# A 16-tile gated cross-attention kernel: one quantisation product moved from VectorE to GpSimd, and four engines' orders of work rearranged

## The chip, the cores and the metric

The kernel runs on one core of one Trainium2 chip. The time is device microseconds (us) of that core for one whole execution. Engines are named as in the profile: PE (TensorE, with PEld for its weight loads), DVE (VectorE), ACT (ScalarE), POOL (GpSimd) and SP (SyncE, which here only issues transfers).

## What is computed

Two layers, each with cross-attention and a feed-forward part, act on x of shape 16 x 128 x 1024. The change lies in the part before the last feed-forward, and in it above all in the first layer's quantised feed-forward. Cut to what matters:

```python
x = x + tanh(g_xattn[0]) * L0_xattn(ctx, ctx, layernorm(x))      # 128x128 scores per tile
x = x + tanh(g_ffn[0]) * L0_ffn(layernorm(x), ...)               # quantised, below
x = x + tanh(g_xattn[1]) * L1_xattn(layernorm(x), ctx, ...)      # 8 heads, windows of 16
x = x + tanh(g_ffn[1]) * L1_ffn(layernorm(x), ...)               # the second phase

def _dynamic_quant(x, inv_smooth):
    xs = x.astype(jnp.float32) * inv_smooth
    scale = jnp.maximum(jnp.max(jnp.abs(xs), axis=-1, keepdims=True) / QMAX, 1e-08)
    q = jnp.clip(jnp.round(xs / scale), -QMAX, QMAX)
    return (q, scale)
# L0_ffn
inter = jax.nn.silu(gate_out) * up_out
inter = jnp.clip(inter, -SWIGLU_LIMIT, SWIGLU_LIMIT).astype(jnp.bfloat16)
qi, si = _dynamic_quant(inter, inv_inter)
out = _quant_gemm(qi, si, w_down, s_wdown)
```

## The kernel before

A tile is 128 tokens by 1024 channels, and there are 16. After a short set-up (weights are loaded and cast, constants are filled), the **first phase** runs 20 steps, 0 to 19, each written out by hand per engine in a function `step`. In step i five stages work on five tiles: A on tile i (first attention), B on i-1 (normalise, quantise, gate and up products), D on i-2 (inner activations, down product, then k and q of the second attention), C on i-3 (windowed attention, in four units u = 0 to 3 of 256 positions) and E on i-4 (what is left of unit 3, and the output product). Steps 4 to 15 have all five stages. Every engine executes its own list in the written order; semaphores hold an instruction until what it needs is there. The **second phase**, dense bf16 products, starts when the first has ended.

The names that matter:

- DVE ends a step with `sig` (L792, the gated product) and begins the next with `inter` (L700, clipped to bf16), `xsi` (L703, `inter` times `inv_inter`), its absolute maximum (L705), the scale and its reciprocal (L708, L711). ACT then rounds `xsi` (L558) and DVE makes `qi` from it (L724), which PE transposes (L814) for the down product (L928).
- Each unit of C has on PE `windows` (L858, V for the windows), `scores` (L842, L845) and `values` (L876, L881); on DVE `subtract_max` (L661 maximum, L665 subtraction), `turn_probs` (L675) and `divide` (L683, L685, L691); on ACT `copy_v` (L509) and `exponential` (L521). SP spreads V into `vbd` by 7 transfers a unit (`place_v`), and `values` waits for them.
- POOL multiplies `xb` by the two smoothing rows (`xsg`, `xsu`, L448), adds the residual `x2` (L453), does small statistics for stage A (`mean_a` L420, `deviation_a` L424 to L430) and for two layer norms (`rstd`, L413, L415), masks k by heads into `kz` in two halves of four instructions each (`masks`, L433, L435: `kz0` columns 0 to 527, `kz1` the rest), and makes the product `uact` (L471) that `sig` waits for.
- ACT has `sum_a` (L489) and `square_a` (L494) for stage A, `copy_q` (L540) for the transposed `qg` and `qu`, and the copy of k into `kp` (L599). `mean_a` waits for `sum_a`, `deviation_a` for `square_a`.

## Time and profile before

| | us |
|---|---|
| median of 3 runs | 1543.29 |
| lowest, highest | 1542.85, 1546.66 |
| the profiled execution, by its own time | 1543.37 |
| its span, first to last instruction | 1541.6 |
| set-up, until the first phase works | about 49 |
| first phase | until about 654 |
| second phase | from about 654 |
| busy: PE, DVE, ACT, POOL | 1391.8, 746.9, 567.4, 332.1 |

The profiled execution lies 0.08 us above the median, and 1.8 us of its time are outside the span. Shares of the whole span mix two phases: PE carries the second, so the first has to be read for itself, one step at a time. In the timelines below a line gives start, duration, engine, line, what is written and read, and in brackets how long the engine had been idle and who ended that.

### The profile page before, as it was taken

To read this page: it belongs to the slowest core of one execution; us is meant where nothing else is said; L and a number is where in the kernel's file an instruction comes from. 1 tells how busy PE (TensorE), PEld (TensorE's weight loads), DVE (VectorE), ACT (ScalarE), POOL (GpSimd) and SP (SyncE) were. 2 spreads that over 40 slices of the span, in tenths; PEclk is the share of its full clock that TensorE was granted. 3 is DMA by queue.
4 is the path that set the end of the run, shared out by engine and by line. 5 is a ranking of instruction groups with operands and counts; after the bars stand their busy time and mean duration, and the time that the engine had idled before them with its cause. 6 is when DMAs were issued, how large, how long until landed. Compare 5 with 4: busy or idle time off the path is not lost. (4 is left out here: it accounts for less than half of the span.)

```text
span 1541.6 us, 33180 instructions
## 1 busy us (share of the span) xinstructions
PE 1391.8 (90%) x14308; PEld 930.9 (60%) x14386; DVE 746.9 (48%) x1342; ACT 567.4 (37%) x823; POOL 332.1 (22%) x434
## 2 busy tenths in 40 slices
PE   6567888888888887679999999999999999999997
PEld 3335555555555554456676676676667766766764
DVE  2257888888888897554441231311411411412303
ACT  0366766776676663245411111121112111111110
POOL 2235544445554443121200000000000000000000
PEclk9789999999999999879999999999999999999999
DMA  9422444444444335166420020020100200200100
GB/s 349 149 102 77 141 124 136 120 126 119 131 144 125 94 85 158 55 218 210 167 83 1 1 83 1 15 69 1 55 29 1 83 1 1 83 1 1 55 1 28
DMA packets 77658, 131.87 MB, mean 86 GB/s; under 512 B 10696, under 2 KB 44232, under 8 KB 77512
## 3 DMA queue, kind: packets, MB, share of 16 engines
q1 hardware_dynamic: 71824, 116.52, 23.8%
q10 hardware_dynamic: 5688, 13.22, 2.3%
q8 instruction: 114, 1.87, 0.5%
q14 instruction: 32, 0.26, 0.1%
HBM read 93.01 MB, written 18.87 MB: 73 GB/s over the span
## 5 line engine op out<-in xcount | busy, mean ns | idle before, releaser
L1220 DVE TENSOR_TENSOR hT<-h,hT 128x512 bf16<-128x512 f32 x80 | 56.3, 704 | 458.4 <-ACT hT L1146 457.6
L1387 PE MATMUL yb<-down_hi,hT 128*128 128x512 bf16 x985 | 231.7, 379 | 2.0
L1167 ACT ACTIVATE h<-ub 128x512 f32<-128x512 f32 x64 | 38.2, 596 | 420.7 <-PE ub L1368 420.7
L1387 PEld LDWEIGHTS yb<-down_hi,hT 128*128 128x128 bf16 x1024 | 100.2, 98 | 110.9
L1368 PE MATMUL ub<-xT_hi,up_hi 128*128 128x256 bf16 x1024 | 132.7, 273 | 0.3 <-DVE h L1285 0.3
L1368 PE MATMUL ub<-xT_lo,up_hi 128*128 128x256 bf16 x1024 | 132.7, 273 | 0.0
L1368 PE MATMUL ub<-xT_hi,up_lo 128*128 128x256 bf16 x1024 | 132.7, 273 | 0.0
L1387 PE MATMUL yb<-down_lo,hT 128*128 128x512 bf16 x512 | 121.0, 379 | 0.0
L1368 PEld LDWEIGHTS ub<-xT_hi,up_hi 128*128 128x128 bf16 x1024 | 100.1, 98 | 17.2 <-issue 0.5
L1368 PEld LDWEIGHTS ub<-xT_hi,up_lo 128*128 128x128 bf16 x1024 | 100.2, 98 | 11.6
L1368 PEld LDWEIGHTS ub<-xT_lo,up_hi 128*128 128x128 bf16 x1024 | 100.2, 98 | 11.6
L1122 POOL TENSOR_TENSOR st<-st,neg_half 128x1 f32<-128x1 f32 x16 | 23.4, 1462 | 375.8 <-DVE st L1197 375.8
L1107 POOL TENSOR_TENSOR st<-st,neg_half 128x1 f32<-128x1 f32 x16 | 8.8, 550 | 381.0 <-DVE st L1197 381.0
L435 POOL TENSOR_SCALAR kz<-kp,headmask 128x528 f32<-128x528 f32 (+1 forms) x128 | 87.3, 702 | 0.0
L1387 PEld LDWEIGHTS yb<-down_lo,hT 128*128 128x128 bf16 x512 | 50.1, 98 | 60.4
L876 PE MATMUL pvbank<-vbd,probsT 128*32 128x136 f32 x1024 | 55.7, 288 | 24.8 <-DVE probsT L675 15.3
L521 ACT ACTIVATE probs<-shifted 128x376 f32<-128x376 f32 x128 | 59.0, 509 | 32.0 <-DVE shifted L665 30.8
L1213 DVE TENSOR_TENSOR xT_lo<-xbank,xT_hi 128x512 bf16<-128x512 f32 x32 | 22.1, 690 | 97.4 <-ACT xT_hi L1139 97.4
L845 PE MATMUL sbank<-kz,qsb 64*32 64x188 f32 x2048 | 67.7, 325 | 0.0
L661 DVE TENSOR_REDUCE top<-sbank 128x16 f32<-128x752 f32 x64 | 59.1, 924 | 10.8 <-PE sbank L845 10.8
L1146 ACT ACTIVATE hT<-h 128x512 bf16<-128x512 f32 x80 | 50.3, 629 | 37.5 <-DVE h L1285 35.4
L1139 ACT ACTIVATE xT_hi<-xbank 128x512 bf16<-128x512 f32 x32 | 19.0, 593 | 118.4 <-PE xbank L1319 118.4
(213 smaller groups left out, 2545.0 us busy)
## 6 DMA issues: line engine op xcount, KB each, us to landing
vbd<-vT SPq DMA_DIRECT2D x224, 68.0 KB
x_tiles<-in_x SPq DMA_DIRECT2D x16, 512.0 KB, 5.2
ctxa<-in_ctx SPq DMA_DIRECT2D x16, 512.0 KB, 7.1
ctxT<-in_ctx_t SPq DMA_DIRECT2D x16, 512.0 KB, 4.0
ctxc<-in_ctx SPq DMA_DIRECT2D x16, 512.0 KB, 3.7
cmix<-in_ctx_mix SPq DMA_DIRECT2D x32, 256.0 KB, 3.8
x_scratch<-x3o ACTq DMA_DIRECT2D x16, 512.0 KB, 4.2
x_tiles<-x_scratch SPq DMA_DIRECT2D x16, 512.0 KB, 6.0
```

The lines of the kernel that those rows point to most:

```text
L435: pool.tensor_scalar(kz[:, h, lo:hi], kp[:, lo:hi], headmask[:, h:h + 1], 1.0, ALU.mult, ALU.mult) \
L521: ins = act.activation(probs[q][:, :, o:o + SPAN], shifted[:].rearrange("p (h b) w -> p h b w", b=2)[:, :, blk, :], ACT.Exp)
L661: dve.tensor_reduce(top[q][:], sj, AX.X, ALU.max).then_inc(oc_.sem, oc_.up())
L845: ins = pe.matmul(dst, qsb[k, t0:t0 + SUB], kz[k, :, t0:t0 + SPAN], start=False, stop=True, skip_group_check=True)
L876: pe.matmul(rows, probsT[q][:, h, 1, :], vbd[q][:, 2:4, :, h, :].rearrange("p b s d -> p (b s) d"), start=True, stop=False, skip_group_che ...
L1122: pool.tensor_tensor(st4[:, 15:16], st4[:, 14:15], half[:], ALU.pow).then_inc(S["y_rstd"], 1)
L1146: act.activation(hT[n % 2][:, 0, 2 * b:2 * b + 2, :].rearrange("p k m -> p (k m)"), h32[b][:], ACT.Copy).then_inc(S["hid_hi"], 1)
L1167: act.activation(h32[b][:], ub[:, b, :], ACT.Relu).then_inc(S["relu_done"], 1)
L1213: dve.tensor_tensor(xT[1][view], xbank[:].rearrange("p (k m) -> p k m", k=4), xT[0][view], ALU.subtract).then_inc(S["xT_lo"], 1)
L1220: dve.tensor_tensor(half_[:, 1, :], h32[b][:], half_[:, 0, :], ALU.subtract).then_inc(S["hid_lo"], 1)
L1368: ins = pe.matmul(ub[:, b, PAIR * hb:PAIR * hb + PAIR], w[wa][:, k, col:col + P], xT[xa][:, k, :], start=(q == 0 and k == 0), stop=(q == 2 ...
L1387: ins = pe.matmul(yb[:, r, HALF * h:HALF * h + HALF], hT[n % 2][:, xa, k, P * r:P * r + P], w[wa][:, k0 + k, HALF * h:HALF * h + HALF], st ...
```

## The change

- POOL multiplies `xsi` (a new semaphore `xsi_ready`) at the start of a step, before `xsg` and `xsu`. DVE does `subtract_max(c, 0)` between `inter` and the maximum of `xsi`.
- On POOL `kz1` (the upper half of the masks) goes from the step that made k to the start of the next one, behind `xsu`; `x2` goes ahead of `mean_a`; `deviation_a` ahead of `kz0`.
- On ACT `copy_q(b, 0)` goes ahead of `sum_a`, and `copy_q(b, 1)` ahead of the copy of k and of `square_a`.
- On DVE `divide(c, 2)` goes ahead of `gact` and `uact`.
- On PE `scores(c, 0)` goes to the head of the step, ahead of `values(e, 3)` and `windows(c, 0)`.

```diff
--- before.py
+++ after.py
@@ -302,7 +302,7 @@
                 gu_read tanh_done xsi_scale xsi_rounded qi_ready qiT_done qiT_copied y_done y_read x2_ready
                 xn2_ready q_done q_copied k_done k_copied kz0_ready kz1_ready vT_done vT_copied v_in0 v_in1 s_done
                 shifted_ready probs_ready probsT_ready pv_done rden_ready pv_read oc_ready o_done x3_ready x3_stored
-                inter_ready prod_ready silu_ready
+                inter_ready prod_ready silu_ready xsi_ready
                 order_d order_a order_b order_c order_mb order_mc""".split()
             S = {n: sem(n) for n in names}
             S.update({f"x_in{p}": x_in[p] for p in range(2)}, **{f"ctxa_in{p}": ctxa_in[p] for p in range(2)})
@@ -440,31 +440,38 @@
                     if i == 0:
                         mean_a(0)
                         deviation_a(0)
+                    if DD:
+                        pool.wait_ge(S["inter_ready"], d + 1)
+                        if d:
+                            pool.wait_ge(S["qi_ready"], d)
+                        pool.tensor_tensor(xsi[:], inter[:], ii[:], ALU.mult).then_inc(S["xsi_ready"], 1)
                     if B:
                         pool.wait_ge(S["xb_ready"], b + 1)
                         for n, inv in enumerate((ig, iu)):
                             if b:
                                 pool.wait_ge(S["qx_ready"], b * 2 - 1 + n)
                             pool.tensor_tensor(xs[n][:], xb[:], inv[:], ALU.mult).then_inc(S["xs_ready"], 1)
+                    if C:
+                        if c:
+                            pool.wait_ge(S["s_done"], c * UNITS)
+                        pool.wait_ge(S["kz0_ready"], H4 * (c + 1))
+                        masks(KH, UP, "kz1_ready")
+                    if DD:
+                        pool.wait_ge(S["y_read"], d + 1)
+                        pool.tensor_tensor(x2[p][:], x2[p][:], x1[p][:], ALU.add).then_inc(S["x2_ready"], 1)
                     if i + 1 < T:
                         mean_a(i + 1)
                     if DD:
-                        pool.wait_ge(S["y_read"], d + 1)
-                        pool.tensor_tensor(x2[p][:], x2[p][:], x1[p][:], ALU.add).then_inc(S["x2_ready"], 1)
                         rstd("c", 2, d)
+                    if i + 1 < T:
+                        deviation_a(i + 1)
+                    if DD:
                         pool.wait_ge(S["k_copied"], d + 1)
                         if d == 0:
                             pool.wait_ge(product_stored, 16 * KL)
                         if C:
                             pool.wait_ge(S["s_done"], c * UNITS + 3)
                         masks(0, KH, "kz0_ready")
-                    if i + 1 < T:
-                        deviation_a(i + 1)
-                    if DD:
-                        if C:
-                            pool.wait_ge(S["s_done"], c * UNITS + UNITS)
-                        pool.wait_ge(S["kz0_ready"], H4 * (d + 1))
-                        masks(KH, UP, "kz1_ready")
                     if B:
                         pool.wait_ge(S["gact_ready"], b + 1)
                         pool.wait_ge(S["gu_read"], b + 1)
@@ -588,10 +595,12 @@
                         round_up(b, 1)
                     if C:
                         exponential(c, 2)
+                    if B:
+                        copy_q(b, 0)
                     if i + 1 < T:
                         sum_a(i + 1)
                     if B:
-                        copy_q(b, 0)
+                        copy_q(b, 1)
                     if DD:
                         act.wait_ge(S["k_done"], d + 1)
                         if d:
@@ -600,8 +609,6 @@
                             .then_inc(S["k_copied"], 1)
                     if i + 1 < T:
                         square_a(i + 1)
-                    if B:
-                        copy_q(b, 1)
                     if E:
                         act.wait_ge(S["x3_ready"], e + 1)
                         act.dma_start(x3_dram[e], x3o[:]).then_inc(S["x3_stored"], 16)
@@ -699,9 +706,10 @@
                         dve.wait_ge(S["silu_ready"], d + 1)
                         dve.tensor_scalar(inter[:], sig[:], LIMIT, -LIMIT, ALU.min, ALU.max) \
                             .then_inc(S["inter_ready"], 1)
-                        dve.wait_ge(S["inter_ready"], d + 1)
-                        dve.tensor_tensor(xsi[:], inter[:], ii[:], ALU.mult).then_inc(od.sem, od.up())
-                        dve.wait_ge(od.sem, od.count())
+                    if C:
+                        subtract_max(c, 0)
+                    if DD:
+                        dve.wait_ge(S["xsi_ready"], d + 1)
                         dve.tensor_reduce(small_b[:, 8:9], xsi[:], AX.X, ALU.max,
                                           apply_absolute_value=True).then_inc(od.sem, od.up())
                         dve.wait_ge(od.sem, od.count())
@@ -709,8 +717,6 @@
                                           ALU.max).then_inc(od.sem, od.up())
                         dve.wait_ge(od.sem, od.count())
                         dve.reciprocal(small_b[:, 10:11], small_b[:, 9:10]).then_inc(S["xsi_scale"], 1)
-                    if C:
-                        subtract_max(c, 0)
                     if E:
                         divide(e, 3)
                     if B:
@@ -776,6 +782,8 @@
                         dve.tensor_tensor(x1[p][:], big1[:], xin[p][:], ALU.add).then_inc(S["x1_ready"], 1)
                         dve.wait_ge(S["x1_ready"], a + 1)
                         moments(x1[p], a, 1, "b")
+                    if C:
+                        divide(c, 2)
                     if B:
                         dve.wait_ge(S["gate_done"], b + 1)
                         dve.scalar_tensor_tensor(gact[:], big0[:, 0:I0], small_b[:, 2:3], wsg[:], ALU.mult,
@@ -784,7 +792,6 @@
                         dve.scalar_tensor_tensor(uact[:], big0[:, I0:2 * I0], small_b[:, 3:4], wsu[:],
                                                  ALU.mult, ALU.mult).then_inc(S["gu_read"], 1)
                     if C:
-                        divide(c, 2)
                         turn_probs(c, 3)
                     if B:
                         dve.wait_ge(S["tanh_done"], b + 1)
@@ -885,11 +892,12 @@
 
                 def step(i, p, turn):
                     (a, b, d, c, e), (A, B, DD, C, E) = tiles_of(i)
+                    if C:
+                        scores(c, 0)
                     if E:
                         values(e, 3)
                     if C:
                         windows(c, 0)
-                        scores(c, 0)
                     if A:
                         pe.wait_ge(S["xn_ready"], a + 1)
                         take("big0")
```

POOL before, in one step with all five stages: from `xsg` to the product `uact`. `spare` and `kz` are the masks.

```order
L448 TENSOR_TENSOR xsu<-xb,inv_up_or_beta 128x1024
L420 TENSOR_TENSOR stats_a<-stats_a,neg_inv 128x1
L453 TENSOR_TENSOR x_0<-x_0 128x1024
L413 TENSOR_TENSOR stats_c<-stats_c,neg_half 128x1
L415 TENSOR_SCALAR stats_c<-stats_c 128x1
L433 TENSOR_TENSOR spare<-neg_half 128x1
L435 TENSOR_SCALAR kz<-kp,headmask 128x528 x4
L424 TENSOR_TENSOR stats_a<-stats_a,pos_inv 128x1
L426 TENSOR_TENSOR stats_a<-stats_a,epsc 128x1
L428 TENSOR_TENSOR stats_a<-stats_a,neg_half 128x1
L430 TENSOR_TENSOR stats_a<-stats_a 128x1
L433 TENSOR_TENSOR spare<-neg_half 128x1
```

The next two rows of it are `kz` with 128x512 and `uact`. POOL now, from the same place of a step:

```order
L447 TENSOR_TENSOR xsi<-inter,ii 128x512
L453 TENSOR_TENSOR xsg<-xb,inv_gate_or_gamma 128x1024
L453 TENSOR_TENSOR xsu<-xb,inv_up_or_beta 128x1024
L433 TENSOR_TENSOR spare<-neg_half 128x1
L435 TENSOR_SCALAR kz<-kp,headmask 128x512 x4
L461 TENSOR_TENSOR x_0<-x_0 128x1024
L420 TENSOR_TENSOR stats_a<-stats_a,neg_inv 128x1
L413 TENSOR_TENSOR stats_c<-stats_c,neg_half 128x1
```

The upper masks now stand directly behind `xsu`, and nothing waits between them; `x2` is the first to follow, and `mean_a` stands behind it.

DVE before, at the border of two steps, from the last `turn_probs` of one to `turn_probs(c, 0)` of the next:

```order
L675 STREAM_TRANSPOSE probsT<-probs 128x768
L792 SCALAR_TENSOR_TENSOR sig<-sig,uact 128x512
L700 TENSOR_SCALAR inter<-sig 128x512
L703 TENSOR_TENSOR xsi<-inter,ii 128x512
L705 TENSOR_REDUCE small_b<-xsi 128x1
L708 TENSOR_SCALAR small_b<-small_b 128x1
L711 RECIPROCAL small_b<-small_b 128x1
L661 TENSOR_REDUCE top<-sbank 128x16
L665 TENSOR_TENSOR shifted<-sbank,top 128x752
```

DVE now, from `gact` to the reciprocal of the scale:

```order
L789 SCALAR_TENSOR_TENSOR gact<-big,small_b,wsg 128x512
L792 SCALAR_TENSOR_TENSOR uact<-big,small_b,wsu 128x512
L682 STREAM_TRANSPOSE probsT<-probs 128x768
L799 SCALAR_TENSOR_TENSOR sig<-sig,uact 128x512
L707 TENSOR_SCALAR inter<-sig 128x512
L668 TENSOR_REDUCE top<-sbank 128x16
L672 TENSOR_TENSOR shifted<-sbank,top 128x752
L713 TENSOR_REDUCE small_b<-xsi 128x1
L716 TENSOR_SCALAR small_b<-small_b 128x1
L719 RECIPROCAL small_b<-small_b 128x1
```

The product `xsi` is gone from DVE, the unit's maximum and subtraction stand in its place, and between `uact` and `sig` only one `turn_probs` is left, where a `divide` stood as well.

## Rows read from the trace of the kernel before

**Rows 1.** Busy time by stretch, steps 8 and 15: engines' us, PEclk, DMA share, GB/s

```profile
322.08:355.85 33.77, 29.51 (x499) 19.30 (x501) 29.50 (x54) 23.11 (x34) 16.45 (x24) 1.00 0.44 134
524.71:555.68 30.97, 28.34 (x454) 18.46 (x460) 29.40 (x54) 19.96 (x29) 15.26 (x19) 1.00 0.29 79
```

**Rows 2.** Timeline of DVE through step 8: start, us, what, idle before

```profile
323.27 0.69 DVE L703 TENSOR_TENSOR xsi<-inter,ii 128x512 f32<-128x512 bf16 x1
...
329.00 0.41 DVE L724 TENSOR_SCALAR qi<-xsi 128x512 bf16<-128x512 f32 x1
...
339.28 1.28 DVE L764 SCALAR_TENSOR_TENSOR x<-big,small_b,wsd 128x1024 f32<-128x1024 f32 x1
...
344.70 1.29 DVE L648 BATCH_NORM_STATS2 stats_c<-x 128x6 f32<-128x512 f32 x2 [2.18 <-POOL x L453]
...
351.93 0.75 DVE L784 SCALAR_TENSOR_TENSOR uact<-big,small_b,wsu 128x512 f32<-128x512 f32 x1
352.59 0.25 DVE L683 RECIPROCAL rden<-pvbank 128x16 f32<-128x16 f32 x1
...
353.70 0.94 DVE L675 STREAM_TRANSPOSE probsT<-probs 128x768 f32<-128x768 f32 x1
355.85 0.69 DVE L792 SCALAR_TENSOR_TENSOR sig<-sig,uact 128x512 f32<-128x512 f32 x1 [1.22 <-POOL uact L471]
```

**Rows 3.** Timeline of POOL in the same step

```profile
342.16 0.19 POOL L420 TENSOR_TENSOR stats_a<-stats_a,neg_inv 128x1 f32<-128x1 f32 x1 [13.64 <-ACT xn L489]
342.31 2.36 POOL L453 TENSOR_TENSOR x<-x 128x1024 f32<-128x1024 f32 x1
...
351.79 2.70 POOL L435 TENSOR_SCALAR kz<-kp,headmask 128x512 f32<-128x512 f32 x4
354.46 1.29 POOL L471 TENSOR_TENSOR uact<-gact,uact 128x512 f32<-128x512 f32 x1
```

**Rows 4.** The page's groups: a unit's maximum; busy us, mean ns, idle before

```profile
L661 DVE TENSOR_REDUCE top<-sbank 128x16 f32<-128x752 f32 x64 | 59.1, 924 | 10.8 <-PE sbank L845 10.8
```

**Rows 5.** Timeline of POOL and DVE, start of steps 2 and 3

```profile
95.39 2.15 POOL L448 TENSOR_TENSOR xsu<-xb,inv_up_or_beta 128x1024 f32<-128x1024 bf16 x1
...
96.61 1.22 DVE L724 TENSOR_SCALAR qi<-xsi 128x512 bf16<-128x512 f32 x1
...
120.05 0.69 DVE L792 SCALAR_TENSOR_TENSOR sig<-sig,uact 128x512 f32<-128x512 f32 x1 [5.09 <-POOL uact L471]
...
125.89 0.87 DVE L724 TENSOR_SCALAR qi<-xsi 128x512 bf16<-128x512 f32 x1
```

**Rows 6.** Timeline of POOL in the set-up

```profile
33.40 1.92 POOL L210 MEMSET vbd<- 128x2176 f32 x1
35.25 0.96 POOL L202 MEMSET ctxc<- 128x1040 f32 x1
36.16 0.55 POOL L203 MEMSET vT<- 128x544 f32 x1
```

**Rows 7.** Timeline of DVE in the set-up

```profile
34.72 4.14 DVE L231 CAST up_w_or_fc_lo<-stage 128x4096 bf16<-128x4096 f32 x1 [3.30 <-DMA stage<-in_up_t]
42.41 2.29 DVE L231 CAST wd<-stage 128x4096 bf16<-128x4096 f32 x1 [3.55 <-DMA stage<-in_down_t]
```

**Rows 8.** Timeline of step 18, unit 0: scores, windows, V's first transfer, values

```profile
622.30 0.28 PE L842 MATMUL sbank<-band,identb 64*32 64x188 bf16 x8
...
623.03 0.69 SPq L350 DMA_DIRECT2D vbd<-nbv  x1
623.37 0.71 PE L858 MATMUL tbank<-wv,ctxc 128*128 128x128 f32 x4
...
629.84 0.44 PE L876 MATMUL pvbank<-vbd,probsT 128*32 128x136 f32 x8 [1.30 <-issue]
```

**Rows 9.** Busy time by stretch in step 16, columns as in the first group

```profile
560.40:563.80 3.40, 1.54 (x52) 1.10 (x53) 3.33 (x7) 1.42 (x3) 1.72 (x1) 0.92 0.37 81
563.80:567.20 3.40, 3.40 (x10) 1.24 (x12) 3.33 (x5) 1.52 (x3) 0.00 (x0) 0.58 0.39 87
```

## The prediction

> **What bounds the kernel now.** I read the busy time by stretch first. The second phase is untouched, so the first decides. Steps 4 to 14 repeat within hundredths: eleven steps of 33.77 us, of which DVE works 29.50 and PE 29.51 [rows 1]. Nearly all of DVE's rest is two waits. One is 2.18 us before the statistics of x2, for POOL's residual addition; one is 1.22 us before `sig`, for POOL's product [rows 2]. POOL itself works 16.45 us of a step. It is late because of its order: the addition (L453) stood behind `mean_a`, which had waited for ACT's sum, so it began at 342.31 although DVE's part was ready at 339.28 + 1.28 = 340.56; the product stood behind four masks of 2.70 us [rows 2, 3]. DVE's list, with POOL's two answers in it, is therefore the period. Step 15 has no `mean_a`, and it takes 30.97 us [rows 1]: that is what the late addition costs.
>
> **The change on paper.** I set the start of `sig` at 0 and follow DVE through one of the eleven steps.
>
> The product leaves DVE: 0.69 us and its gap, 0.72 [rows 2]. On POOL it costs 1.2 us, an estimate from half of `xsu`'s 2.15 with its fixed part [rows 5] and from the 1.29 us of `uact` [rows 3]. DVE does the first unit's maximum and subtraction meanwhile, two instructions of 0.92 us [rows 4], together about 1.8, so nobody waits for it as long as `scores(c, 0)` is done; it now leads PE's step and waits for q alone, as PE's next work did before. If that cover failed, its price would be up to 1.2 us a step. The scale arrives 1.8 - 0.72 = 1.1 us later, behind it ACT's rounding, and its slack ahead of `qi` was about that: `qi` would be issued at 6.1 instead of 329.00 - 322.08 = 6.92.
>
> The addition ahead of `mean_a` starts right behind DVE: 340.64 instead of 342.31, 1.67 us earlier. DVE's wait falls from 2.18 to 0.52, and DVE is next. `mean_a` is then held by the addition; `square_a`, ACT's only user of it, now stands behind three copies, which cover that.
>
> The product `uact` without the masks ahead: it begins 0.08 us behind DVE's `uact` and takes 1.29. Between DVE's `uact` and `sig` one `turn_probs` is left (0.94), since the `divide` (353.70 - 352.59 = 1.11) has moved ahead [rows 2]. So 1.41 less 0.9 leaves a wait of 0.53 instead of 1.22: 0.67 us saved. `deviation_a` and the lower masks lie earlier on POOL and end about 1 us before that product is wanted.
>
> Up to here 33.77 - 0.72 - 1.67 - 0.67 = 30.7. Against it, V's way: `windows(c, 0)` now stands behind a `scores` and before ACT's `copy_v`, so V's transfers start about 0.8 us later. In step 18 they took 629.84 - 623.03 = 6.8 us from the first issue to `values` [rows 8]; with that, `values(c, 0)` comes some 0.4 us after PE is ready for it, and turning the first probabilities waits 0.4 for the exponential. I add 0.5 (bounds 0 and 1.1): **31.2 us a step**, if nothing else is in the way.
>
> **What stands in the way.** The upper masks are not gone. They now follow `xsu` at once, so from its `xsi` on POOL runs without a gap: 1.24 + 1.2, twice 2.11 for `xsg` and `xsu`, then `spare` and four masks, 2.87. It ends at 9.5. And `qi` (L724) is an instruction that doesn't run beside POOL. With POOL idle it takes 0.41 us [rows 2]. Issued at 96.61, while `xsu` ran until 97.54, it took 1.22, and at 125.89 in step 3, against an `xsu` until 126.48, it took 0.87 [rows 5]: both end 0.28 us after POOL's. In all full steps before, POOL was idle when `qi` came. Now `qi` is issued at 6.1, inside `xsu` (4.5 to 6.7), with masks queued behind it.
>
> By the Trainium skill, "SBUF — State Buffer", section "Who interferes with whom", a two-port VectorE instruction and a GpSimd instruction exclude each other, and the one that issues first keeps the shared ports for one whole instruction. The two rows above agree.
>
> Does DVE get in between two instructions of POOL? The nearest rows are the set-up's. A cast of 2.29 us, issued at 34.72 during a memset, took 4.14 [rows 7], so it began to work at 34.72 + 1.85 = 36.57. POOL's memsets in that time ended at 35.32, 36.21 and 36.71 [rows 6]. The cast got in at neither of the first two borders, but 0.14 us before the end of the train, as `qi` did 0.1 before the end of `xsu`. I take this as the rule: DVE waits for the whole train. Then `qi` starts to work at 9.5 - 0.12 = 9.4 and ends at 9.8, where it ended at 7.33. Everything of DVE behind it is 2.46 us later, the exponential and V's way are covered by that, and the savings of 1.67 and 0.67 follow. The step is 33.77 + 2.46 - 1.67 - 0.67 = **33.9 us**.
>
> Sum of this case, against the 1543.37 of the profiled execution (0.08 above the median):
> - steps 4 to 14: 11 x 0.12 = +1.3;
> - step 15, which had no late addition to win back: to 33.9 from 30.97, +2.9;
> - step 3: `qi` ended at 126.76 - 120.05 = 6.7, so 3.1 later, of which 1.2 falls into a wait for PE; less 1.67 and 0.67: -0.4;
> - step 2, where `sig` waited 5.09 us for a product behind the upper masks [rows 5], and no masks follow `xsu` yet: -2.9 for them, +0.4 for the later scale, -2.5;
> - steps 16 and 17 have A, then B missing; the late `qi` and the freed product about cancel: 0, bounds -3 and +2;
> - step 18: `windows(c, 0)` is behind `scores` (623.37 - 622.30 = 1.07 us) which waits for q; V's 6.8 us decide there [rows 8], so +1.6, bounds 0 and +1.7.
>
> Together +2.9: 1546.3, and the forecast is **1547** with a little of the third case below in it. That is +0.24%, which measuring hardly tells from no change (0.3% is about the limit here).
>
> **Rivals.**
>
> *DVE gets in behind `xsu`* (chance 0.33). It would do so if a waiting DVE instruction is served at the next border of two POOL instructions. By the section of the Trainium skill named above, taken by the letter, this is so, since the ports are kept for one instruction; the time by it is that of this case. `qi` then works at 6.6 to 7.0, `turn_probs` waits no longer than for the exponential, and 31.2 holds: 11 x -2.57 = -28.3; step 3 -2; step 2 -2.5; step 15 +0.2; steps 16 and 17 -2; step 18 +1.6. Sum -33: **1510.5**. For it speaks that memsets only write, while `xsu` and the masks also read, and that one cast is one case. Against it speak two lost borders of that cast.
>
> *PE cools down in the wait for `qi`* (chance 0.20). If `qi` comes at 9.8, PE has nothing between the end of stage A's scores at about 7.9 and 9.8: nearly 2 us idle in each full step. In step 16 PE was idle 0.9 and 1.4 us with little between them, and the granted clock fell from 0.92 to 0.58 of 2.4 GHz, so for most of the next stretch to the lower level of 1.2 GHz [rows 9]. Here, too, the output product follows `qi`. It has 1.1 us of slack before DVE's `divide(c, 0)`, and then 0.9 us are lost in the down product and the third scores. In all 13 steps that is +11.7: **1558**, slower by 1%. It decides from about two falls in 13 steps on, where the time passes 0.3%.
>
> *The first unit's scores are late* for DVE, so the cover of POOL's `xsi` isn't there (0.05, with whatever else is unforeseen): up to 1.2 us a step beside the other cases, between 1520 and 1565.
>
> **How the numbers follow.** Whole train 0.42, near 1547 (own range 1541 to 1552); let in 0.33, near 1510; cooled PE 0.20, 1550 to 1562; rest 0.05. The range for eight in ten has to reach from the second case to the middle of the third: 1508 to 1558. Faster by over 0.3% (under 1538.7): the 0.33 and 0.03 of the rest, 0.36. Within it: 0.30, two thirds of the first case. Slower (over 1547.9): a third of the first, the third case, the rest, 0.34.
>
> **What would show it.** In the changed kernel's profile, in a full step: the duration of `qi` (3.7 us if issued at 6.1 under the whole train, 0.9 if let in, 0.41 if my times of POOL are wrong); DVE's wait before x2's statistics, near 0.5; the wait before `sig`, near 0.5; no wait for `xsi`; the period, 33.9 or 31.2; the clock of the stretch behind `qi`; `values(c, 0)` waiting for a transfer only in the second case. The prediction is wrong in its base if `qi` takes 0.41 us with POOL at work, or if the addition still starts over 0.3 us behind DVE.

## The result, and the profile after

| | before | after |
|---|---|---|
| median, us | 1544.55 (4 runs, 1542.85 to 1546.66) | 1518.14 (4 runs, 1515.40 to 1520.96) |
| ratio, 95% interval | | 0.983 (0.980 to 0.986) |
| the profiled execution; its span | 1543.37; 1541.6 | 1520.13; 1518.3 |
| busy: PE, DVE, ACT, POOL | 1391.8, 746.9, 567.4, 332.1 | 1397.8, 740.7, 565.0, 352.2 |

The change made the kernel 1.7% faster. The forecast of 1547 was wrong in direction; the time lies between it and the first rival, 1510.5, and that rival's mechanism is what the trace shows.

The eleven full steps took 33.77 us each before. By stretch, four of the steps after (columns as in [rows 1]): steps 9, 14, 15 and 16. (The full step of 322.08 to 355.85 that the text ahead calls step 8 is, counted from the first `sig`, step 9; the eleven are alike.)

```profile
309.56:340.58 31.02, 29.59 (x516) 19.39 (x505) 29.05 (x54) 22.91 (x34) 17.85 (x25) 1.00 0.47 144
466.18:498.36 32.18, 29.39 (x516) 19.46 (x505) 29.14 (x53) 22.99 (x34) 17.78 (x25) 1.00 0.44 136
498.36:529.37 31.01, 29.59 (x516) 19.40 (x505) 29.05 (x53) 20.43 (x29) 16.55 (x20) 1.00 0.33 95
529.37:557.45 28.08, 25.01 (x456) 15.49 (x440) 25.63 (x43) 17.96 (x25) 16.43 (x19) 1.00 0.33 90
```

A full step is now 31.01 us at best and 32.18 at worst; the mean of steps 4 to 14, from the `sig` at 151.30 to that at 498.36, is 31.55. DVE's waits in these eleven steps, before and then after (who waits, for whom, us in all, times, longest):

```profile
DVE stats_c L648 <- POOL x L453: 24.0, 11, 2.2
DVE sig L792 <- POOL uact L471: 13.4, 11, 1.2
```

```profile
DVE sig L799 <- POOL uact L478: 7.1, 11, 0.6
DVE stats_c L655 <- POOL x L461: 5.7, 11, 0.5
DVE rden L690 <- PE pvbank L888: 3.3, 6, 0.9
DVE top L668 <- PE sbank L852: 1.7, 9, 0.2
```

So 37.4 us of waiting became 17.8, 5.0 of it for PE, for which DVE never waited before in these steps. The rows of DVE in step 9 that answer to [rows 2]:

```profile
312.46 0.68 DVE L713 TENSOR_REDUCE small_b<-xsi 128x1 f32<-128x512 f32 x1
315.63 0.84 DVE L730 TENSOR_SCALAR qi<-xsi 128x512 bf16<-128x512 f32 x1
330.10 1.29 DVE L655 BATCH_NORM_STATS2 stats_c<-x 128x6 f32<-128x512 f32 x2 [0.52 <-POOL x L461]
340.58 0.69 DVE L799 SCALAR_TENSOR_TENSOR sig<-sig,uact 128x512 f32<-128x512 f32 x1 [0.65 <-POOL uact L478]
```

and those of POOL that answer to [rows 3] and [rows 5]:

```profile
310.80 1.17 POOL L447 TENSOR_TENSOR xsi<-inter,ii 128x512 f32<-128x512 bf16 x1 [0.41 <-DVE inter L707]
311.93 2.15 POOL L453 TENSOR_TENSOR xsg<-xb,inv_gate_or_gamma 128x1024 f32<-128x1024 bf16 x1
314.04 2.15 POOL L453 TENSOR_TENSOR xsu<-xb,inv_up_or_beta 128x1024 f32<-128x1024 bf16 x1
316.16 0.37 POOL L433 TENSOR_TENSOR spare<-neg_half 128x1 f32<-128x1 f32 x1
316.50 2.69 POOL L435 TENSOR_SCALAR kz<-kp,headmask 128x512 f32<-128x512 f32 x4
327.70 2.37 POOL L461 TENSOR_TENSOR x<-x 128x1024 f32<-128x1024 f32 x1 [8.51 <-DVE x L770]
339.19 1.27 POOL L478 TENSOR_TENSOR uact<-gact,uact 128x512 f32<-128x512 f32 x1 [1.54 <-DVE uact L792]
```

`qi` is issued at 315.63, inside `xsu`, which ends at 316.19, and ends at 316.47. The masks are still to come: DVE got in behind `xsu`, and `spare`, the next on POOL, is the one that is late (0.37 us, where it takes 0.19 elsewhere). The text ahead says that nothing waits between `xsu` and the masks: POOL was not idle there, but its list has two semaphore waits at that place, both met. So these rows alone don't say whether DVE gets in at every border of two instructions or only where the list has a wait.

The ledger of the two profiled executions (from the `sig` starts, the start of the last `x3o` and of the first `ub` product of the second phase):

| stretch | before | after | difference | first rival's sum |
|---|---|---|---|---|
| until the `sig` with which step 3 begins | 120.05 | 119.77 | -0.3 | -2.5 |
| step 3 | 33.16 | 31.53 | -1.6 | -2 |
| steps 4 to 14 | 371.50 | 347.06 | -24.4 | -28.3 |
| step 15 | 30.97 | 31.01 | 0.0 | +0.2 |
| step 16 | 32.08 | 28.08 | -4.0 | with 17: -2 |
| step 17 to the last `x3o` | 64.65 | 70.84 | +6.2 | step 18: +1.6 |
| from there to the second phase's products | 19.36 | 20.45 | +1.1 | 0 |
| the rest | 869.8 | 869.6 | -0.3 | 0 |

The sum is -23.3. The medians differ by 26.4: the four runs after lie in two pairs (1515.4, 1516.2 and 1520.1, 1521.0), and the profiled one is of the upper pair, at a granted clock of 0.969 against 0.973 in the lower one. What sets the pair was not found.

### The profile page after: what moved, and what is told of

Its sections match the earlier page's. It is cut to its first block and busy times, and to the rows that moved or that the text cites. A ratio compares the mean times of both kernels' runs of the same rounds, so it can differ in the third digit from the quotient of the medians.

```text
span 1518.3 us, 33273 instructions
## 1 busy us (share of the span) xinstructions
PE 1397.8 (92%) x14386; PEld 932.8 (61%) x14386; DVE 740.7 (49%) x1326; ACT 565.0 (37%) x823; POOL 352.2 (23%) x450
## 5 line engine op out<-in xcount | busy, mean ns | idle before, releaser
L1395 PE MATMUL yb<-down_hi,hT 128*128 128x512 bf16 x1024 | 238.8, 379 | 0.0
L461 POOL TENSOR_TENSOR x<-x 128x1024 f32<-128x1024 f32 x16 | 37.8, 2364 | 151.1 <-DVE x L770 151.1
```

Of the source, the lines that this page charges most:

```text
L461: pool.tensor_tensor(x2[p][:], x2[p][:], x1[p][:], ALU.add).then_inc(S["x2_ready"], 1)
L1395: ins = pe.matmul(yb[:, r, HALF * h:HALF * h + HALF], hT[n % 2][:, xa, k, P * r:P * r + P], w[wa][:, k0 + k, HALF * h:HALF * h + HALF], st ...
```

## Experiments

Ratios are to the kernel before on the same chip, with 95% intervals; the changed kernel's own is 0.983. "Mean step" is that of steps 4 to 14. Times after `sig` count from its start, as ahead.

### Does DVE wait for a whole train?

**The product back on DVE**, so that `qi` comes when the masks are at work.

> The changed kernel with one part undone: `xsi` is again multiplied on DVE, between `inter` and its maximum, and the first unit's maximum and subtraction stand behind the scale again; every other move stays. By the trace of the changed kernel, with the start of `sig` at 0: DVE's list is 0.72 us longer ahead of `qi`, so `qi` is issued at 6.9; POOL starts `xsg` at 2.2 instead of 2.37, ends `xsu` at 6.45 and works on the four upper masks, one behind the other with no wait between, from 6.6 to 9.3 (0.67 us each). `qi` is thus issued inside the first mask. Theory L (DVE is let in at the next border between two instructions of POOL): `qi` ends at 7.6, 0.65 us after its issue, the next mask begins later by that, and the step is about 0.65 us longer than 31.5: near 1526. Theory W (the masks are a train that keeps DVE out; in the changed kernel DVE got in behind `xsu` only because a wait for two semaphores stands there in POOL's list): `qi` ends at 9.6, 2.7 us after its issue, and the step is 2.7 us longer: near 1550.

```diff
-                        pool.tensor_tensor(xsi[:], inter[:], ii[:], ALU.mult).then_inc(S["xsi_ready"], 1)
...
                             .then_inc(S["inter_ready"], 1)
-                    if C:
-                        subtract_max(c, 0)
+                        dve.wait_ge(S["inter_ready"], d + 1)
+                        dve.tensor_tensor(xsi[:], inter[:], ii[:], ALU.mult).then_inc(od.sem, od.up())
...
                         dve.reciprocal(small_b[:, 10:11], small_b[:, 9:10]).then_inc(S["xsi_scale"], 1)
+                    if C:
+                        subtract_max(c, 0)
```

1518.95 us, ratio 0.983 (0.981 to 0.985), mean step 31.64. POOL and DVE in one step:

```profile
280.71 2.86 POOL L435 TENSOR_SCALAR kz<-kp,headmask 128x512 f32<-128x512 f32 x4
```

```profile
281.07 0.61 DVE L726 TENSOR_SCALAR qi<-xsi 128x512 bf16<-128x512 f32 x1
```

`qi` ends at 281.68, with three masks to come, and the four masks take 2.86 instead of 2.69 us: it was let in between the first and the second, where POOL's list has no wait. Theory L holds for masks, W falls. The step is 0.6 us longer than the changed kernel's shortest, 31.01, as L says, but from step 5 on PE has no idle time of over 0.3 us here that the profile can't put down to a releaser (a stall, below). The mean step comes out nearly the same, and the time isn't L's 1526. With the other moves in place, the product's move to POOL gains nothing that can be measured in the whole time.

**The masks between `xsg` and `xsu`.**

> The changed kernel with the upper masks between `xsg` and `xsu` instead of behind `xsu` (the waits of `xsu` and of the masks stand ahead of the masks, none between the last mask and `xsu`). With the start of `sig` at 0, the masks then work from 4.7 to 7.4 and `xsu` from 7.4 to 9.5; `qi`, issued at 6.1, falls into the second or third mask (borders near 6.0 and 6.7). Theory L (let in at the next border between two instructions): `qi` ends at 7.0, duration 0.9, as now; the maximum of `xsu` waits 0.1 to 0.2 us for the later `xsu`: 1518 to 1522. Theory W (kept out until POOL's list has a wait): `qi` ends at 9.8, duration 3.7, and the step is 2.9 us longer: near 1553. Between them, if only the masks hold together and `xsu` counts as another train: `qi` ends at 7.7, 0.7 us a step, near 1527.

```diff
-                            pool.tensor_tensor(xs[n][:], xb[:], inv[:], ALU.mult).then_inc(S["xs_ready"], 1)
...
+                        pool.tensor_tensor(xs[0][:], xb[:], ig[:], ALU.mult).then_inc(S["xs_ready"], 1)
...
                         masks(KH, UP, "kz1_ready")
+                    if B:
+                        pool.tensor_tensor(xs[1][:], xb[:], iu[:], ALU.mult).then_inc(S["xs_ready"], 1)
```

1517.79 us, ratio 0.982 (0.980 to 0.985). POOL, then DVE:

```profile
282.65 2.86 POOL L435 TENSOR_SCALAR kz<-kp,headmask 128x512 f32<-128x512 f32 x4
285.48 2.14 POOL L461 TENSOR_TENSOR xsu<-xb,inv_up_or_beta 128x1024 f32<-128x1024 bf16 x1
```

```profile
284.09 0.87 DVE L733 TENSOR_SCALAR qi<-xsi 128x512 bf16<-128x512 f32 x1
```

Issued in the third mask, ended at 284.96, before the fourth was through. L again.

**Memsets instead of masks.** What remained was the cast of [rows 7], which had lost two borders.

> The changed kernel with five memsets of 128x512 put between `xsg` and `xsu` on POOL (one into a tile of its own, four into the upper halves of `kz`, which the masks write over later); the result is the same. They work from 4.5 to 6.9 after `sig`, 0.47 us apart, with no wait between them nor ahead of `xsu` (6.9 to 9.0), and `qi` is issued at 6.1, inside the fourth. Theory L (any border of two instructions): `qi` ends at 6.7, duration 0.6. Theory M (memsets hold together, as those of the set-up seemed to): `qi` ends at 7.15, duration 1.1, or, with `xsu` in the train, at 9.3, duration 3.2. The time itself says little, as `xsu` comes later: 1520 to 1530 by L, up to 1560 by the last.

```diff
+                        pool.memset(dump[:], 0.0).then_inc(S["train"], 1)
+                        for h in range(H4):
+                            pool.memset(kz[:, h, KH:UP], 0.0).then_inc(S["train"], 1)
+                    if B:
+                        pool.tensor_tensor(xs[1][:], xb[:], iu[:], ALU.mult).then_inc(S["xs_ready"], 1)
```

One run, 1520.21 us. POOL, then DVE:

```profile
315.95 1.93 POOL L462 MEMSET kz<- 128x512 f32 x4
317.84 2.31 POOL L464 TENSOR_TENSOR xsu<-xb,inv_up_or_beta 128x1024 f32<-128x1024 bf16 x1
```

```profile
317.11 1.05 DVE L742 TENSOR_SCALAR qi<-xsi 128x512 bf16<-128x512 f32 x1
```

Issued in the third of these four (the fourth memset of five), `qi` lost the border to the last one, and ended at 318.16, 0.28 behind it, with `xsu` late by 0.16 us. It took 1.04 to 1.06 us in each of steps 4 to 16. The first form of theory M holds.

**The same with one small addition ahead of the last memset.**

> The kernel with the memset train (memset_train) with one addition of 128x1 put ahead of the last of the five memsets. Without it `qi`, issued at 6.07 after `sig` inside the fourth memset (5.9 to 6.4), was kept out at the border to the fifth and ended at 7.12, 0.28 us behind the fifth. Theory K (the border opens when the next instruction is not a memset): `qi` ends at 6.65, duration 0.57, and the small addition is the one that is late (0.4 instead of 0.2 us). Theory T (the border stays shut until the memsets are through, whatever small thing stands among them): `qi` ends at 7.3, duration 1.2.

```diff
                         for h in range(H4):
+                            if h == 3:
+                                pool.tensor_tensor(small_p[:], half[:], half[:], ALU.add).then_inc(S["train"], 1)
                             pool.memset(kz[:, h, KH:UP], 0.0).then_inc(S["train"], 1)
```

One run, 1520.27 us:

```profile
315.54 1.46 POOL L465 MEMSET kz<- 128x512 f32 x3
316.96 0.36 POOL L464 TENSOR_TENSOR small_p<-neg_half 128x1 f32<-128x1 f32 x1
317.27 0.52 POOL L465 MEMSET kz<- 128x512 f32 x1
```

```profile
316.70 0.58 DVE L745 TENSOR_SCALAR qi<-xsi 128x512 bf16<-128x512 f32 x1
```

0.58 instead of 1.05, and the addition is the one that is late. Theory K: the border is shut only when a memset follows a memset.

**Waits between the set-up's memsets.**

> The changed kernel with two waits that are long met put into POOL's list of the set-up, one ahead of the second memset of `ctxc` and one ahead of the second one of `vT`. Before, DVE's cast, issued during the memset of `vbd` (at 34.72 in the kernel before, 35.01 in the changed one), took 4.14 and 3.95 instead of 2.29 us and began to work only near the end of the third memset. Theory W (DVE gets in where POOL's list has a wait, met or not): the cast begins at the end of the memset of `vbd`, duration 2.8 or less, and the memset of `ctxc` is the one that is late. Theory M (memsets are let through whatever stands between them): 3.9 to 4.1, as before. The whole time is that of the changed kernel, 1518.

```diff
+                        if p:
+                            pool.wait_ge(ones_set, 1)
                         pool.memset(ctxc[p][:], 0.0)
+                        if p:
+                            pool.wait_ge(consts_in, 16 * len(loads))
                         pool.memset(vT[p][:], 1.0).then_inc(ones_set, 1)
```

One run, 1517.12 us. The cast, and POOL's memsets beside it:

```profile
34.87 3.95 DVE L235 CAST up_w_or_fc_lo<-stage 128x4096 bf16<-128x4096 f32 x1 [3.25 <-DMA stage<-in_up_t]
```

```profile
35.21 0.96 POOL L204 MEMSET ctxc<- 128x1040 f32 x1
36.12 0.55 POOL L207 MEMSET vT<- 128x544 f32 x1
36.84 2.37 POOL L211 TENSOR_SCALAR vT<-vT,halves 128x8 f32<-128x8 f32 x2 [0.17 <-POOL vT L207]
```

The cast took the 3.95 us that it takes in the changed kernel, so theory M holds: a wait that is met doesn't open the border either. The two small products behind the last memset take 2.37 us, as they did before, where without the cast they take 0.55: there DVE did get in.

### What each part is worth

**`mean_a` first again.**

> The changed kernel with one part undone: POOL's `mean_a` again ahead of the residual addition `x2`. In the changed kernel the addition starts at 18.14 after `sig`, and ACT's `sum_a`, now behind the copy of the transposed `qg`, ends at 20.49. Theory: the addition then starts at 20.75, 2.6 us later, DVE's wait ahead of x2's statistics is 3.1 instead of 0.52, and DVE's list carries it to the end of the step: 12 steps of 2.6 us, near 1549, as slow as before the change. Rival: part of it falls into the 0.65 us of wait ahead of the next `sig`: 2.0 a step, 1542.

```diff
+                    if i + 1 < T:
+                        mean_a(i + 1)
                     if DD:
                         pool.wait_ge(S["y_read"], d + 1)
                         pool.tensor_tensor(x2[p][:], x2[p][:], x1[p][:], ALU.add).then_inc(S["x2_ready"], 1)
-                    if i + 1 < T:
-                        mean_a(i + 1)
```

1552.61 us, ratio 1.006 (1.004 to 1.007), mean step 34.17: slower than before the change. The wait ahead of the statistics in one step:

```profile
349.91 1.29 DVE L654 BATCH_NORM_STATS2 stats_c<-x 128x6 f32<-128x512 f32 x2 [2.37 <-POOL x L463]
```

The wait is shorter than the expected 3.1 us, as DVE now waits for PE and ACT too, but the mean step is the expected 2.6 us longer.

**The upper masks back.**

> The changed kernel with one part undone: the upper masks again behind the lower ones, ahead of POOL's product. In the changed kernel the lower masks end at 28.1 after `sig` and the product starts at 29.63. Theory: the upper masks then work from 28.1 to 31.0, the product starts 1.4 us later, and the wait ahead of `sig` is 2.0 us instead of 0.65; 12 to 13 steps: near 1536. `qi`, with nothing behind `xsu`, is issued and ends as now (0.84 us): the masks behind `xsu` cost DVE nothing. Rival, by the prediction's own rule of the train: `qi` would gain by the missing train; it can't gain more than the 0.0 that the row of 0.84 leaves.

```diff
-                        pool.wait_ge(S["kz0_ready"], H4 * (c + 1))
-                        masks(KH, UP, "kz1_ready")
...
                         masks(0, KH, "kz0_ready")
+                        if C:
+                            pool.wait_ge(S["s_done"], c * UNITS + UNITS)
+                        pool.wait_ge(S["kz0_ready"], H4 * (d + 1))
+                        masks(KH, UP, "kz1_ready")
```

1534.15 us, ratio 0.994 (0.992 to 0.995), mean step 32.44:

```profile
348.64 0.69 DVE L798 SCALAR_TENSOR_TENSOR sig<-sig,uact 128x512 f32<-128x512 f32 x1 [2.09 <-POOL uact L477]
```

`qi` took 0.83, with nothing behind `xsu`: the masks there cost it nothing.

**PE's order back.**

> The changed kernel with one part undone: PE's step begins again with `values(e, 3)`, `windows(c, 0)`, `scores(c, 0)`. In the changed kernel DVE's maximum starts 1.07 after `sig` and the last probabilities are turned 0.65 before it. Theory: `values` then runs from -0.6 to 0.4, `windows` to 1.5, the scores to 2.4, and DVE waits 1.3 us for them in each full step: 12 x 1.3 = +16, and the end of the first phase, where V started 3 us late, gives back 4 to 6: near 1529. Rival: `values(e, 3)` and `windows` fit into the 1.3 us in which PE waits for q, the scores come less than 0.5 us late: 1515.

```diff
-                    if C:
-                        scores(c, 0)
                     if E:
                         values(e, 3)
                     if C:
                         windows(c, 0)
+                        scores(c, 0)
```

1532.15 us, ratio 0.992 (0.990 to 0.995), mean step 32.64:

```profile
319.49 0.94 DVE L668 TENSOR_REDUCE top<-sbank 128x16 f32<-128x752 f32 x1 [1.89 <-PE sbank L852]
```

**ACT's order back.**

> The changed kernel with one part undone: ACT's list as before the change, `sum_a` ahead of both `copy_q`, the second one behind the copy of k and `square_a`. With the two POOL moves alone, PE waited 1.27 us in each step for the copy of the transposed `qu` ahead of `windows(c, 3)`, and DVE 0.2 and 0.98 us for the gate and up products behind it. Theory: the same 1.3 us come back here; the up product is covered by `divide(c, 2)` and the 1.2 us by which it ended early, but q comes 1.3 us later, and the first unit's scores, which have 0.4 us of slack, are 0.9 us late for DVE: 12 x 0.9, near 1529. Rival: `sum_a` and `square_a` earlier let the small statistics of stage A, and with them the lower masks, come earlier, and nothing waits: 1518.

```diff
-                    if B:
-                        copy_q(b, 0)
                     if i + 1 < T:
                         sum_a(i + 1)
                     if B:
-                        copy_q(b, 1)
+                        copy_q(b, 0)
...
                         square_a(i + 1)
+                    if B:
+                        copy_q(b, 1)
```

1531.25 us, ratio 0.990 (0.988 to 0.993), mean step 32.70. PE, then DVE:

```profile
337.85 0.71 PE L865 MATMUL tbank<-wv,ctxc 128*128 128x128 f32 x4 [1.27 <-ACT quT L547]
```

```profile
315.51 0.94 DVE L668 TENSOR_REDUCE top<-sbank 128x16 f32<-128x752 f32 x1 [0.63 <-PE sbank L852]
```

**`divide(c, 2)` back.**

> The changed kernel with one part undone: `divide(c, 2)` stands again behind DVE's `gact` and `uact`. In the changed kernel DVE waits 0.65 us in each step for POOL's product, which starts 0.1 us behind DVE's `uact` (28.75 + 0.74 after `sig`), while the lower masks ended at 28.1. Theory: `uact` comes 1.1 us earlier, the product with it, its 1.27 us lie beside the `divide` and `turn_probs`, and the wait of 0.65 goes; the first unit's scores, which hang on q, then come about 0.15 us late: 0.5 us a step gained, 13 times 0.5, near 1512. Rival: the product is held by something else on POOL (the lower masks, the small statistics) or the up product is not ready at 27.7: no gain, 1518.

```diff
-                    if C:
-                        divide(c, 2)
                     if B:
                         dve.wait_ge(S["gate_done"], b + 1)
...
                     if C:
+                        divide(c, 2)
                         turn_probs(c, 3)
```

1517.35 us, ratio 0.983 (0.980 to 0.986), mean step 31.43. The wait ahead of `sig` is gone and two steps took 30.73, but in the others DVE now waits for PE, 1.20 us in this one:

```profile
291.27 0.26 DVE L690 RECIPROCAL rden<-pvbank 128x16 f32<-128x16 f32 x1 [1.20 <-PE pvbank L887]
```

**Two POOL moves alone**, on the kernel before: the edits of mean_first and masks_back, the other way round.

> The kernel before with two moves on POOL alone: `x2` ahead of `mean_a`, and the upper masks behind `xsu` of the next step. `xsi` stays on DVE, and the lists of DVE, ACT and PE are those of before. From the kernel before, with `sig` at 0: the addition starts at 18.6 instead of 20.2, so DVE's wait ahead of x2's statistics falls by 1.67; the product starts right behind DVE's `uact` and ends beside the `divide` and `turn_probs`, so the 1.22 ahead of `sig` go, in all 33.77 - 1.67 - 1.22 = 30.9. `qi`, issued at 6.9 into the first mask, costs 0.2 more, as in the run with `xsi` on DVE, where 0.72 us of DVE's list moved nothing. Theory: these two moves hold the whole gain: 31.1 to 31.6 a step, near 1515. Rival: without the first scores at the head of the step, PE is late for DVE's maximum once DVE's list is shorter: 32.3 a step, near 1528.

1532.35 us, ratio 0.992 (0.990 to 0.995), mean step 33.09. Theory fell, and the rival's time is nearer, but the larger part has another reason. The first scores are 0.53 us late, as the rival says. `qi`, issued about 0.1 us ahead of the end of the first mask, took 0.41 us and cost nothing. And PE stands before `windows(c, 3)`, for ACT's copy of the transposed `qu`, so that DVE waits for the up product:

```profile
335.28 0.71 PE L859 MATMUL tbank<-wv,ctxc 128*128 128x128 f32 x4 [1.27 <-ACT quT L541]
```

```profile
341.11 0.75 DVE L785 SCALAR_TENSOR_TENSOR uact<-big,small_b,wsu 128x512 f32<-128x512 f32 x1 [0.98 <-PE big L966]
```

Undone alone, the first four parts of this section cost some 35, 17, 14 and 11 us (differences of the ratios), together three times the whole gain. They aren't addends: the two POOL moves alone win 0.7 us a step, and the waits for the first scores and for the up product stand where POOL's stood.

### PE's stalls, and the end of the first phase

A stall here is idle time of PE that the profile puts down to no releaser. The longest full step, 14, shows what stretches a step beyond 31.0. PE, then DVE:

```profile
473.37 1.94 PE L914 MATMUL big<-ctxT,xnT 128*128 128x128 f32 x16 [1.44 <-issue]
```

```profile
478.45 0.26 DVE L690 RECIPROCAL rden<-pvbank 128x16 f32<-128x16 f32 x1 [0.90 <-PE pvbank L888]
```

In steps 4 to 14 the changed kernel has six stalls of over 0.3 us, 5.0 us in all.

**V's windows first.**

> The changed kernel with `windows(c, 0)` ahead of `scores(c, 0)` at the head of PE's step, and `values(e, 3)` behind both. In the changed kernel PE is idle 1.31 us in each step ahead of `scores(c, 0)`, for ACT's copy of q, and `windows(c, 0)` (1.1 us) needs nothing of that. Theory: the scores start at the same time, V's way starts up to 0.8 us earlier in a full step and 3 us earlier in steps 17 and 18 (in the changed kernel the first V copy came 3 us later after the q product there than before the change), so the end of the first phase gets back 3 to 6 us; in the full steps PE has 1.1 us more room for its stalls of about 1 us without a releaser, of which the mean step pays 0.5: another 0 to 4 us. 1508 to 1515. Rival: V's way is set by ACT's list and by the 2 MB of loads that stand ahead of it in SP's queue in step 17: 1518.

```diff
                     if C:
+                        windows(c, 0)
                         scores(c, 0)
                     if E:
                         values(e, 3)
-                    if C:
-                        windows(c, 0)
```

1516.52 us, ratio 0.981 (0.979 to 0.983), mean step 31.45. From the last `sig` to the last `x3o` it takes 67.0 us instead of 70.8, as expected; the full steps gain only 0.1, and the whole time can't be told from the changed kernel's. PE is earlier in its list, and stands longer, 14.0 us in twelve stalls:

```profile
284.13 0.55 PE L852 MATMUL sbank<-kz,qsb 64*32 64x188 f32 x14 [1.28 <-issue]
```

**The two loads later.**

> The changed kernel with SP's two 512 KB loads for the next tile moved: the one of x behind `place_v(c, 1)` instead of at the head of the step, the one of the context (`ctxa`) behind the load of `ctxT`. The changed kernel's full steps take 31.01 us at least and 31.55 on average; in the long ones PE stands still for about 1 us near 5 to 7 us after `sig` with no releaser. Theory F: PE waits there for its own instructions, which are fetched by the same transfer engines that the two loads keep full at that time. With the loads elsewhere the stalls go, all full steps take 31.0, and steps 4 to 14 give 11 x 0.54 = 6 us: 1510 to 1513. Rival: the stalls belong to a place in the instruction list and not to the traffic: they stay, 1518; or the loads now delay V's transfers of the second half of the step: slower, up to 1530.

Each load moves with its `if` and its wait:

```diff
-                        sp.dma_start(xin[1 - p][:], x[i + 1]).then_inc(S[f"x_in{1 - p}"], 16)
...
-                        sp.dma_start(ctxa[1 - p][:], ctx_in[i + 1]).then_inc(S[f"ctxa_in{1 - p}"], 16)
...
                         place_v(c, 1)
+                        sp.dma_start(xin[1 - p][:], x[i + 1]).then_inc(S[f"x_in{1 - p}"], 16)
...
                         sp.dma_start(ctxT[:], ctx_t[i + 1]).then_inc(ctxT_in, 16)
+                        sp.dma_start(ctxa[1 - p][:], ctx_in[i + 1]).then_inc(S[f"ctxa_in{1 - p}"], 16)
```

1513.77 us, ratio 0.981 (0.979 to 0.982), mean step 31.15; the whole time is just above the expected 1513, and its interval overlaps the changed kernel's. The last five full steps took 30.99 to 31.01, but the seven ahead of them 31.02 to 31.43. The first 3.5 us of step 14 and the next 3.5, in the changed kernel and with the loads moved (last three columns: clock, share of the transfer engines, GB/s):

```profile
466.18:469.68 3.50, 3.50 (x96) 3.08 (x80) 3.43 (x5) 2.44 (x3) 2.98 (x4) 1.00 0.93 344
469.68:473.18 3.50, 2.25 (x58) 1.86 (x57) 3.36 (x9) 3.01 (x5) 3.50 (x4) 1.00 0.46 175
```

```profile
458.25:461.75 3.50, 3.50 (x96) 3.07 (x80) 3.43 (x5) 2.45 (x3) 2.99 (x4) 1.00 0.52 204
461.75:465.25 3.50, 3.44 (x68) 2.88 (x67) 3.36 (x9) 3.00 (x5) 3.50 (x4) 1.00 0.09 20
```

PE works 3.44 of the second 3.5 us instead of 2.25, and in steps 4 to 14 three stalls of over 0.3 us are left, 1.3 us in all. So the place of the loads matters, which is shown. It isn't enough for a stall: with `xsi` back on DVE the loads stood where they stand in the changed kernel, and there was one stall, 0.64 us in step 4. That PE waits for its own instructions is argued only: nothing in the trace names what it waits for. The profile has one packet of the instruction queue between 471 and 472 us, beside the beginning of the stall of step 14, and with the loads moved between 460 and 461, where PE doesn't stop. That fits and proves nothing.

**The same on the kernel before.**

> The kernel before with the same edit as in loads_late: SP's loads of x and of the context later in the step. Theory F2: PE's stalls near these loads were there before as well but fell into its slack ahead of DVE (all eleven full steps took 33.77 within 0.01), so the edit gains nothing: within 2 us of the kernel before. Rival: the first steps and the end of the phase gain from it as they did in loads_late, where the first `sig` came 3.3 us earlier than in the changed kernel: 3 us faster, 1541.

1545.21 us, ratio 1.000 (0.999 to 1.001), mean step 33.75: nothing gained. The trace of before has no stall of over 0.3 us in these steps. PE waited 0.8 us for DVE's `shifted` near the place where the changed kernel stalls; whether stalls lay hidden in that wait is not shown.

**Step 2.** In the changed kernel DVE waits 1.28 us for the uncovered product in step 2, and PE's down product ran at the lower clock.

> The changed kernel, but in step 2 alone (the first tile, where no unit's maximum stands in DVE's list) `xsi` is multiplied on DVE again. In the changed kernel DVE waits 1.28 us there for POOL's product, the down product comes 1 us later and runs at the lower clock (3.57 instead of 1.89 us), and the step takes 28.7 us; with all products on DVE it took 25.3. Theory: the 3.3 us are this one step's: `sig` of step 3 starts at about 116.5 instead of 119.8, and the kernel is 3 us faster, 1515. Rival: the clock falls in step 2 anyway in some executions (it took 27.2 with the loads moved, POOL's product in place): within 1 us of the changed kernel.

```diff
-                    if DD:
+                    if DD and C:
                         pool.wait_ge(S["inter_ready"], d + 1)
...
+                        if not C:
+                            dve.wait_ge(S["inter_ready"], d + 1)
+                            dve.tensor_tensor(xsi[:], inter[:], ii[:], ALU.mult).then_inc(S["xsi_ready"], 1)
```

Its profiled execution took 3685.62 us, so its trace shows nothing of step 2; the three others took 1516.16 to 1519.97 us, median 1518.35, ratio 0.982 (0.980 to 0.984). The rival holds: nothing gained. In the version below with the same edit step 2 took 27.7 us, and from 100 to 105 us the granted clock was 0.57. Step 2 took between 24.1 and 30.6 us over these kernels. It was 24.1 in two_moves and 25.3 in xsi_dve, with a clock of 1.00 from 100 to 105, and 28.7 in the changed kernel and 30.6 in masks_back, with a clock of 0.50 there. The time goes with the clock; what decides the clock stays open.

**Together.**

> The changed kernel with four edits: `windows(c, 0)` at the head of PE's step ahead of the scores (1.6 us gained alone), `divide(c, 2)` behind `gact` and `uact` (alone it took DVE's wait ahead of `sig` away, and the steps without a PE stall fell from 31.0 to 30.7), SP's loads of x and of the context later in the step, and the loads for the second phase in step 17 behind the last transfers of V. If PE's stalls go with the loads: full steps of 30.4 to 30.7, so 12 x 1.0 = 12 us, and 2 to 4 us more from step 17, where the first `values` waited 3.8 us: 1501 to 1505. If they stay: 1513.

The edits of v_first, divide_back and loads_late, and for the second phase's loads, with the waits and the load of `x_tiles` that go with them:

```diff
-                        for src, hi, lo, stage in fc1_pieces:
-                            sp.dma_start(stage, src).then_inc(fc1_in, 16)
...
                         place_v(c, 2)
                         place_v(c, 3)
+                        for src, hi, lo, stage in fc1_pieces:
+                            sp.dma_start(stage, src).then_inc(fc1_in, 16)
```

1496.06 us (1493.66 to 1500.77), ratio 0.970 (0.967 to 0.972): 3% faster than before, by the two ratios 1.4% faster than the changed kernel, and more than expected. Mean step 30.46, ten of the eleven between 30.42 and 30.45; DVE works 28.82 of this one:

```profile
298.57:329.01 30.44, 29.52 (x498) 19.47 (x500) 28.82 (x55) 22.78 (x35) 18.18 (x25) 1.00 0.47 143
```

From the last `sig` to the last `x3o` it takes 64.6 us, as before the change. Together the edits gain what `divide_back` and `v_first` didn't show alone. The stalls are not gone: PE has twelve of over 0.3 us in steps 4 to 14, 6.9 us in all, like this one, but DVE never waits more than 0.2 us for PE.

```profile
365.52 2.02 PE L913 MATMUL big<-ctxT,xnT 128*128 128x128 f32 x16 [0.61 <-issue]
```

Which of the edits keeps them off DVE is not shown.

> The four edits of best2 and the one of first_on_dve. best2 took 1496.1, its step 2 27.2 us. Theory: step 2 takes 24 to 25.5, the rest as in best2: 1493 to 1495. Rival: no gain, 1496.

Here with step 2's product on DVE as well: 1496.86 us, ratio 0.969 (0.967 to 0.972), no gain over that. The rival holds.

## Why the prediction was wrong

**The failed step** is "I take this as the rule: DVE waits for the whole train". It had `qi` end at 9.8 after `sig`; it ended at 6.9, and a full step took 31.0 to 32.2 us instead of 33.9. The cast of [rows 7] and its two lost borders were read rightly, and memset_train shows one such loss again. What was wrong was to carry a row of memsets over to a train of masks and products. The text named the difference ("memsets only write"), but only as a reason for the rival. The two rows of [rows 5] had `qi` beside a product, but couldn't settle it: behind the `xsu` that ended at 97.54 POOL's next instruction began at 106.38, so there was no border at which `qi` could be let in or kept out. By the Trainium skill, "SBUF — State Buffer", section "Who interferes with whom", the first to issue keeps the shared ports for its whole instruction: the runs agree for products and masks (0.84, 0.87 and 0.61 us), and for memsets in a row they differ (1.05 us, a border lost); there the measurement decides.

**Point by point.**
- Addition ahead of `mean_a`: wait 2.18 to 0.52. Measured 0.52; right. mean_first shows its weight.
- Product without masks ahead: wait 1.22 to 0.53. Measured 0.65; 0.12 more, and masks_back shows its weight.
- `xsi` on POOL in 1.2 us with no wait: 1.17, done at 311.97, wanted at 312.46; right for full steps. Of the 0.72 us of DVE's list, `qi` takes 0.43 back, as it now waits; in the whole time xsi_dve shows no gain.
- `qi` issued at 6.1: issued at 6.07; right. Its duration, were it let in, was given as 0.9: 0.84.
- V's way, +0.5 a step: it did not bind. In steps 4 to 15 PE stood ahead of a `values` with no releaser, or for a transfer, only once, for 0.28 us. Instead the steps were on average 0.54 us longer than the shortest, 31.01. PE's stalls, a cost that the text didn't have, are in the longer ones; that the first rival's 31.2 stands near 31.55 is partly luck.
- Step 18, +1.6 with bounds 0 and 1.7: mis-sized, and step 17 was missed. PE before and after, the q product of tile 15 and V's first windows:

```profile
615.51 3.78 PE L819 MATMUL big<-xn,wq 128*128 128x512 f32 x4 [5.06 <-ACT xn L615]
621.20 0.72 PE L858 MATMUL tbank<-wv,ctxc 128*128 128x128 f32 x4
```

```profile
588.30 3.78 PE L826 MATMUL big<-xn,wq 128*128 128x512 f32 x4 [5.07 <-ACT xn L622]
593.28 0.36 PE L849 MATMUL sbank<-band,identb 64*32 64x188 bf16 x8 [1.21 <-ACT qsb L631]
597.05 0.85 PE L865 MATMUL tbank<-wv,ctxc 128*128 128x128 f32 x4
605.37 0.44 PE L883 MATMUL pvbank<-vbd,probsT 128*32 128x136 f32 x8 [2.20 <-issue]
```

The line of `windows` at 623.37 in [rows 8] is unit 1's; unit 0's is the one at 621.20. These windows came 5.7 us behind the start of the q product and now come 8.8, since both the scores, which wait for ACT's copy of q, and `values(e, 3)` stand ahead. The wait for q took 1.21 us and the scores 1.80, at a granted clock of 0.50, where the sum had 1.07 in all; `values` came 14.3 behind it [rows 8] and now 17.1. In step 17 the first `values` waited 3.8 us, and the stretch is 6.2 us longer in all. v_first gives 3.8 of them back.
- Step 2, -2.5 in this case: -0.3 measured. The wait ahead of `sig` fell from 5.09 to 1.52 us, but DVE's `uact` began at 117.50 instead of 114.21: from 100 to 105 us the granted clock was 0.50 instead of 1.00, and the down, gate and up products took longer.
- Steps 16 and 17, "the late `qi` and the freed product about cancel", bounds -3 and +2: step 16 alone gave -4.0. The clock of 0.58 in it before [rows 9] was 1.00 after; that it fell before was not in the sum.
- PE cooling down: the clock is 1.00 in all full steps; the case fell with the train.

The range, 1508 to 1558, holds the time because the rival was given 0.33; the larger chance stood on one row, of another kind of instruction.

## What to carry to other kernels

A row measured on one kind of instruction doesn't stand for another kind: memsets in a row kept `qi` out at a border, masks and products didn't. Where no row of the trace has the case to be costed, here `qi` with masks queued behind the product, the mechanism is open, and neither way should carry the forecast alone. Where a reordering takes several waits away at once, no part's share can be read by undoing it alone; add up the waits of the engine that sets the period. And when the period shrinks, look for waits that didn't show until then: DVE never waited for PE at 33.8 us a step, and did at 31.5.
